# Layernorm statistics ahead of the condition's columns, w_attn split on VectorE alone, and identity products in TensorE's waits

## What was changed

- VectorE's program no longer handles the bias columns before the statistics of the first half; the reordering of the bias comes behind them, in mod_cols, and the bias columns are copied behind the modulation columns. TensorE transposes the bias after the modulation columns' products.
- ScalarE's split_attn stage is gone. VectorE makes both parts of w_attn, the pieces of q and k first, and TensorE's q and k stages wait for those pieces alone.
- The first h_T waits for each normalized tile instead of all four.
- TensorE's list puts one half's v before the modulation rows' products (m) and the other behind them: `TTqqmrjVVo` becomes `kkTTkkqqVmrVjo`.
- New on TensorE are products of the identity with itself, 128 x 128 in fp32, written to a part of PSUM that nothing reads: 10 before the condition's transposes, 7 before the modulation columns' products, and 11 stages (k) of 4 each: two before h_T, two behind it, five in a row behind the last proj (p), two more further on.

Lines that are only "..." are left out.

```diff
--- before.py
+++ after.py
@@ -29,6 +29,7 @@
 Q_PARTS = (0, 0, 1)
 K_PARTS = (0, 1, 0)
 ROW_TILE = 64
+WARM_STAGES, WARM_PRODUCTS = 11, 4
 
 
 ENGINES = ("pe", "act", "dve", "pool", "sp")
@@ -36,10 +37,10 @@
 STAGES = {
     "pe": {"s": "scores", "v": "values", "g": "gate", "h": "hq_T", "u": "up", "r": "row_max", "d": "down",
         "q": "qk", "w": "w_T", "T": "h_T", "p": "proj", "V": "v", "x": "xq_T", "c": "check", "m": "mod_rows",
-        "o": "rows_T", "j": "w_proj"},
+        "o": "rows_T", "j": "w_proj", "k": "warm"},
     "act": {"s": "scores", "g": "gate", "h": "hq_T", "r": "row_max", "y": "y_out", "a": "h_abs", "q": "qk",
         "v": "v_spread", "w": "w_T", "T": "h_T", "l": "ln2", "V": "v", "b": "w_abs", "x": "x_abs", "X": "xq_T",
-        "n": "ln1", "p": "split_attn"},
+        "n": "ln1"},
     "dve": {"g": "gate", "u": "up", "h": "hq_T", "r": "row_max", "y": "y_recip", "d": "down", "o": "h_round",
         "s": "h_scale", "q": "qk", "w": "w_T", "n": "y_norm", "T": "h_T", "l": "ln2", "t": "ln2_stats",
         "p": "proj", "W": "w_round", "c": "w_scale", "x": "x_quant", "X": "x_round", "Q": "xq_T",
@@ -55,13 +56,14 @@
 
 ORDER = {
     "pe": (
-        "TTqqmrjVVossqssvqssTTvrvsvssVssvsvrssvvqswssvqsvvrsswvsVsvsswvrvswssvsqsvsvsqsvssvsTwssvwTswvrwv"
-        "ssVVsvsqsvvssqwssvvswwwssvssvrspvvspssvsqsvssvsqsvssTxsvsvgurgvvssuTsgussgvvssVsvsvssuhssvxshvrv"
...
-        "grhhsvvsusvvsxdpvssgvsvuhvgsuhrvvssgsvvussvgsvusvvsdxvvhhgugdhuhgpugduxhhgugudhhgugudhhcdhhd"),
+        "kkTTkkqqVmrVjossqssvqssTTvrvsvssVssvsvrssvvqswssvqsvvrsswvsVsvsswvrvswssvsqsvsvsqsvssvsTwssvwTsw"
...
+        "svvsgrhhsvvsusvvsxdpvssgvsvuhvgsuhrvvssgsvvussvgsvusvvsdxvvhhgugdhuhgpkkkkkugdukxhhgugudkhhgugud"
+        "hhcdhhd"),
     "act": (
-        "pnTTqqnrVVvssvvsqsvqsTsTrsbssysssbrVssyssqsbqswrsssywVbssnsvrssbswysqswssbsqsssTswwsTsvwvvwbrssV"
+        "nTTqqnrVVvssvvsqsvqsTsTrsbssysssbrVssyssqsbqswrsssywVbssnsvrssbswysqswssbsqsssTswwsTsvwvvwbrssV"
...
@@ -226,12 +228,13 @@
 
     def qk_units():
         return [(u, ten) for u in range(CC) for ten in (1, 0)]
+    for i in range(WARM_STAGES):
+        add('pe', 0, 'warm', (i,))
     add('sp', 0, 'load_x', (0,))
     add('pool', 0, 'late_consts', (), [('pool', 0, 'ln1_stats', 0)])
     add('pool', 0, 'late_places', (), [('pool', 0, 'ln1_stats', 0)])
     add('dve', 0, 'mod_cols', (), [('dve', 0, 'ln1_stats', 0)])
-    add('act', 0, 'split_attn', (), [('sp', 0, 'load_x', 0)])
-    add('dve', 0, 'split_attn', (), [('act', 0, 'split_attn')])
+    add('dve', 0, 'split_attn', (), [('sp', 0, 'load_x', 0)])
 
 
     def front(b, hf):
@@ -672,7 +675,7 @@
                 if name in ("w_T", "h_T", "qk", "v", "proj", "xq_T", "gate", "up", "hq_T", "down")]
         ORDER = {use: i for i, use in enumerate(USES)}
 
-        SETUP = ("late_consts", "late_places", "split_attn", "mod_cols", "mod_rows", "rows_T", "w_proj",
+        SETUP = ("warm", "late_consts", "late_places", "split_attn", "mod_cols", "mod_rows", "rows_T", "w_proj",
                  "late_loads", "load_down", "store_rows", "w_scale", "w_abs", "w_round", "w_T", "w_fix", "check", "flag")
 
         def every_stage(stages, engine, first=0):
@@ -1175,18 +1178,6 @@
             act.wait_ge(loaded["c"], 16)
             nc.scalar.activation(cond_tanh, cond, ACT.Tanh, scale=0.5).then_inc(cond_tanhed, 1)
 
-            def by_place(w, cc):
-
-                return w[:, cc, 0:2 * C].rearrange("p (y d m) -> p y m d", m=NM, d=D)
-
-            def split_attn(n):
-                act.wait_ge(loaded["wattn"], 16)
-                for cc in range(CC):
-                    raw = raw_attn[:, cc, 0:2 * C].rearrange("p (y m d) -> p y m d", m=NM, d=D)
-                    nc.scalar.activation(by_place(wqkv[0], cc), raw, ACT.Copy).then_inc(attn_hi, 1)
-                    nc.scalar.activation(wqkv[0][:, cc, 2 * C:3 * C], raw_attn[:, cc, 2 * C:3 * C], ACT.Copy
-                                         ).then_inc(attn_hi, 1)
-
             def w_T(n, k):
                 wait_bank(act, written, 0, ("w_T", k))
                 i, cc, s = k // (2 * CC), (k // 2) % CC, k % 2
@@ -1339,7 +1330,7 @@
                                      ).then_inc(max_hi, 1)
 
             stages = {"w_abs": w_abs, "x_abs": x_abs, "h_abs": h_abs,
-                      "split_attn": split_attn, "w_T": w_T, "ln1": ln1, "h_T": h_T, "qk": qk, "v": v, "ln2": ln2,
+                      "w_T": w_T, "ln1": ln1, "h_T": h_T, "qk": qk, "v": v, "ln2": ln2,
                       "v_spread": v_spread_, "scores": scores, "y_out": y_out_, "xq_T": xq_T,
                       "gate": gate, "hq_T": hq_T}
             every_stage(stages, "act")
@@ -1358,27 +1349,31 @@
             dve.wait_ge(cond_multiplied, 1)
             made.add(nc.vector.tensor_copy(cond_T[:, :, :].rearrange("p c b -> p (c b)"), ps_cond))
 
-            dve.wait_ge(loaded["biases"], 2 * 16)
-            nc.vector.tensor_copy(bias_rows[:, 1, :].rearrange("p (y d m) -> p y m d", m=NM, d=D),
-                                  bias_rows[:, 0, :].rearrange("p (y m d) -> p y m d", m=NM, d=D)).then_inc(bias_made, 1)
-            dve.wait_ge(bias_multiplied, 1)
-            nc.vector.tensor_copy(bias_cols[:, :, :], ps_bias_cols).then_inc(bias_made, 1)
             def mod_cols_(n):
 
+                dve.wait_ge(loaded["biases"], 2 * 16)
+                nc.vector.tensor_copy(bias_rows[:, 1, :].rearrange("p (y d m) -> p y m d", m=NM, d=D),
+                                      bias_rows[:, 0, :].rearrange("p (y m d) -> p y m d", m=NM, d=D)).then_inc(bias_made, 1)
                 dve.wait_ge(cond_multiplied, 2)
                 nc.vector.tensor_copy(mod_cols[:, 0, :, :], ps_cols[:, 0, :, :]).then_inc(cols_made, 1)
                 nc.vector.tensor_scalar(mod_cols[:, 1, :, :], ps_cols[:, 1, :, :], 1.0, None, ALU.add
                                         ).then_inc(cols_made, 1)
+                dve.wait_ge(bias_multiplied, 1)
+                nc.vector.tensor_copy(bias_cols[:, :, :], ps_bias_cols).then_inc(bias_made, 1)
+
+            def attn_pieces():
+                for cc in range(CC):
+                    yield (raw_attn[:, cc, 0:2 * C].rearrange("p (y m d) -> p y m d", m=NM, d=D),
+                           *(w[:, cc, 0:2 * C].rearrange("p (y d m) -> p y m d", m=NM, d=D) for w in wqkv))
+                for cc in range(CC):
+                    yield (raw_attn[:, cc, 2 * C:3 * C], *(w[:, cc, 2 * C:3 * C] for w in wqkv))
 
             def split_attn(n):
-                dve.wait_ge(attn_hi, 2 * CC)
-                for cc in range(CC):
-                    raw = raw_attn[:, cc, 0:2 * C].rearrange("p (y m d) -> p y m d", m=NM, d=D)
-                    hi, lo = (w[:, cc, 0:2 * C].rearrange("p (y d m) -> p y m d", m=NM, d=D) for w in wqkv)
+                dve.wait_ge(loaded["wattn"], 16)
+                for i, (raw, hi, lo) in enumerate(attn_pieces()):
+                    nc.vector.tensor_copy(hi, raw).then_inc(attn_hi, 1)
+                    dve.wait_ge(attn_hi, i + 1)
                     nc.vector.tensor_tensor(lo, raw, hi.bitcast(F32), ALU.subtract).then_inc(attn_lo, 1)
-                    hi, lo = (w[:, cc, 2 * C:3 * C] for w in wqkv)
-                    nc.vector.tensor_tensor(lo, raw_attn[:, cc, 2 * C:3 * C], hi.bitcast(F32), ALU.subtract
-                                            ).then_inc(attn_lo, 1)
 
             def mod_rows(n):
 
@@ -1676,17 +1671,24 @@
 
         @block.tensor
         def _(pe):
+
+            def keep_warm(many):
+
+                for _ in range(many):
+                    nc.tensor.matmul(psS[:, 2, 0:P], ident[:, :], ident[:, :], start=True, stop=True)
+
+            def warm(n, i):
+                keep_warm(WARM_PRODUCTS)
+
             pe.wait_ge(consts_made, IDENT)
+            keep_warm(10)
             pe.wait_ge(cond_made, 2)
             for cc in range(CC):
                 last = nc.tensor.transpose(ps_cond[:, cc * B:(cc + 1) * B], cond_silu[:, cc * P:(cc + 1) * P],
                                            ident[0:B, 0:B])
             last.then_inc(cond_multiplied, 1)
-            pe.wait_ge(bias_made, 1)
-            for i in range(2):
-                last = nc.tensor.transpose(ps_bias_cols[:, i, :], bias_rows[:, i, :], ident[0:4 * CC, 0:4 * CC])
-            last.then_inc(bias_multiplied, 1)
             pe.wait_ge(cond_made, 3)
+            keep_warm(7)
             pe.wait_ge(loaded["mod_cols"], 16)
             for k in range(2):
                 for cc in range(CC):
@@ -1695,6 +1697,10 @@
                         last = nc.tensor.matmul(ps_cols[:, k, cc, :], raw_mod[:, ck, first:first + P],
                                                 cond_T[:, ck, :], start=(ck == 0), stop=(ck == CC - 1))
             last.then_inc(cond_multiplied, 1)
+            pe.wait_ge(bias_made, 1)
+            for i in range(2):
+                last = nc.tensor.transpose(ps_bias_cols[:, i, :], bias_rows[:, i, :], ident[0:4 * CC, 0:4 * CC])
```

(20 more changed lines are left out.)

## The program it belongs to

```python
def reference(x, w_attn, b_attn, w_proj, b_proj, w_gate, w_up, w_down, c, wmod):   # x: 16 x 1024 x 256
    sa, ca, ga, sb, cb, gb = silu(c) @ wmod            # six rows of 256 for each batch element
    ga, gb = sign(ga) * max(|ga|, 0.25), sign(gb) * max(|gb|, 0.25)
    h = layernorm(x) * (1 + ca) + sa
    q, k, v = split(h @ w_attn + b_attn)               # 16 heads of 16
    att = softmax(causal(q @ k.T / 4))
    x = x + ga * ((att @ v) @ w_proj + b_proj)
    h = layernorm(x) * (1 + cb) + sb
    # fp4_linear: both operands to FP4 (E2M1) with one scale per block of 16, then a product
    hidden = silu(fp4_linear(h, w_gate)) * fp4_linear(h, w_up)      # 704 wide
    return x + gb * fp4_linear(hidden, w_down)
```

## Where the time went without the edit

| | |
|---|---|
| median of 3 runs | 392.71 us (392.55 to 392.76) |
| the profiled execution: span of the slowest core | 389.7 us |
| spans of the eight cores | 386.6 to 389.7 us |
| busy: TensorE, VectorE, ScalarE, GpSimd | 87%, 71%, 65%, 53% of the span |
| TensorE's busy tenths in 40 slices | 0579989899999999999999999799999989768881 |
| TensorE's granted clock in tenths | 9996989999999999999999999999999999989996 |

### Profiler output for the unedited kernel

One profiled execution on the slowest core, in us unless ns is written; L12 is line 12 of the kernel. 1 busy time (PEld: TensorE's weight loads), 2 busy tenths in 40 slices (PEclk: granted clock), 3 DMA queues, 4 the chain that ended last, 5 costly groups with the idle time before them and its releaser, 6 DMA issues. The chain is left out here.

```text
span 389.7 us, 7802 instructions; the slowest of 8 cores (386.6 to 389.7 us)
## 1 busy us (share of the span) xinstructions
PE 339.5 (87%) x2591; PEld 227.5 (58%) x2591; DVE 276.3 (71%) x542; ACT 253.3 (65%) x390; POOL 205.9 (53%) x323
## 2 busy tenths in 40 slices
PE   0579989899999999999999999799999989768881
PEld 0559444444535474577657757576767657667650
DVE  4442359867966876564897949886989898689850
ACT  1433978999998998866768777378557684223220
POOL 8301644604143618673896596766666747462710
PEclk9996989999999999999999999999999999989996
DMA  6926244574363040236124422002002001100001
GB/s 174 299 75 140 62 131 95 113 191 85 115 156 94 12 109 3 50 64 149 46 61 100 104 62 49 9 4 61 5 4 76 3 9 33 32 1 28 2 29 34
DMA packets 27573, 27.95 MB, mean 72 GB/s; under 512 B 8678, under 2 KB 19588, under 8 KB 27524
## 3 DMA queue, kind: packets, MB, share of 16 engines
q1 hardware_dynamic: 27524, 27.36, 28.3%
HBM read 10.30 MB, written 2.11 MB: 32 GB/s over the span
## 5 line engine op out<-in xcount | busy, mean ns | idle before, releaser
L1279 ACT ACTIVATE prob<-psS 128x1024 f32<-128x1024 f32 (+2 forms) x160 | 146.1, 941 | 39.0 <-PE psY L1815 23.9
L1093 POOL TENSOR_SCALAR_AFFINE_SELECT prob<-prob 128x128 f32<-128x128 f32 (+1 forms) x176 | 64.5, 394 | 69.0 <-ACT prob L1279 68.4
L1752 PE MATMUL psW<-wgu,xqT 128*128 128x352 f32 x384 | 75.1, 339 | 11.1 <-DVE hqT L1602 5.0
L1815 PE MATMUL psY<-prob,v_ones 128*17 128x256 f32 (+1 forms) x960 | 79.9, 427 | 5.5 <-POOL prob L1093 5.0
L1752 PEld LDWEIGHTS psW<-wgu,xqT 128*128 128x128 f32 x384 | 61.8, 191 | 22.2 <-issue 10.5
L1795 PE MATMUL psS<-qst,kst 64*128 64x256 f32 (+1 forms) x480 | 67.2, 361 | 2.1 <-ACT prob L1279 1.1
L1795 PEld LDWEIGHTS psS<-qst,kst 64*128 64x128 f32 x480 | 37.3, 186 | 46.8 <-issue 27.5
L1815 PEld LDWEIGHTS psY<-prob,v_ones 128*17 128x17 f32 x960 | 18.6, 96 | 35.1 <-POOL prob L1093 13.1
L854 DVE SCALAR_TENSOR_TENSOR arena<-step,arena 128x704 f32<-128x704 bf16 (+1 forms) x22 | 25.4, 1155 | 10.1 <-ACT step L849 9.8
L1752 PE MATMUL psW<-hT,wqkv 128*128 128x512 f32 x96 | 28.8, 441 | 2.8 <-DVE hT L1478 2.8
L1150 POOL TENSOR_TENSOR arena<-arena,h_scales 128x64 f32<-128x64 f32 (+1 forms) x30 | 27.6, 919 | 2.4
(11 more groups left out here) (150 smaller groups left out, 507.7 us busy)
## 6 DMA issues: line engine op xcount, KB each, us to landing
kst<-parts_k SPq DMA_DIRECT2D x48, 128.0 KB, 2.4
qst<-parts_q SPq DMA_DIRECT2D x48, 128.0 KB, 2.5
x_norm<-x SPq DMA_DIRECT2D x4, 512.0 KB, 5.8
x_res<-x SPq DMA_DIRECT2D x8, 256.0 KB, 2.8
out<-x_res SPq DMA_DIRECT2D x8, 256.0 KB, 2.2
y_all<-y_raw SPq DMA_DIRECT2D x48, 32.0 KB
prob<-w_mod SPq DMA_DIRECT2D x1, 1024.0 KB, 13.1
rows<-mod_dram SPq DMA_DIRECT2D x4, 256.0 KB, 4.3
```

Source lines behind the costliest of these rows:

```text
L1093: ins = nc.gpsimd.affine_select(out=tile, in_=tile, compare_op=ALU.is_ge, fill=0.0, base=0, pattern=[[0, places], [1, P]], channel_multipl ...
L1279: nc.scalar.activation(weights(n, sg, g, kb, r), score_banks(n, sg, g, kb, r), ACT.Exp, scale=D ** -0.5).then_inc(exped, 1)
L1752: last = nc.tensor.matmul(out_ap, *((a, w) if weight_moves else (w, a)), start=(i == 0), stop=(i == len(todo) - 1))
L1815: last = nc.tensor.matmul(psY[j * M:j * M + D + 1, off:off + w], v_ones[:, kb, g * GH + j, :], weights(n, sg, g, kb, r)[:, t, i * w:(i + 1 ...
```

## Timing with the edit

Run time went down by 1.3%.

Measured side by side, the changed kernel took 387.02 us (median; 386.76 to 387.56) against 392.63 us for the kernel before: a ratio of 0.9866, with a 95% interval of 0.9844 to 0.9889. The change makes the kernel faster by 5.3 to 5.6 us.

What follows compares the result with a forecast made beforehand. TensorE was taken as bound at the start by the chain from the statistics to hT. The terms 1.8 + 1.3 + 1.0 + 0.3 = 4.4 us, less 0.6, gave 3.8 us: 388.9 us, range 386.3 to 392.0.

Steps and rivals of the forecast that it cites:

- The start of q and k: At the start: without the split on ScalarE the first q begins near 20.6 us instead of 22.4, 1.8 us gained.
- The speed of the first twelve products: First twelve q and k products: identity products may have TensorE at speed, up to 2.1 us, taken as 1.3.
- v ahead of the small products: One of the two v stages runs before the small products that precede the clock's fall: about 1 us.
- Near the end: Identity products fill the 5.02 us wait before twelve products: up to 1.5 us of TensorE's time, 0.3 counted.
- The carry: Behind the start, fixed stages and a busy TensorE carry most through; 0.6 us off for ScalarE and transfers.
- The way to the other side: Identity products delay the start by 3 us, overrun the end's wait by 1 to 2: about 394 us; slower, 0.11.

## Looking back

### Why the prediction was right in the main, and too small

The prediction was 388.9 us with a range of 386.3 to 392.0, faster; the kernel took 387.02 us against 392.63. Direction and range held. The gain was 5.6 us where 3.8 were forecast.

**The main cause** is the start, in two parts of about the same size. VectorE takes the first half's statistics before it deals with the bias, for whose transfer it had waited until 9.15 us, and TensorE fills its waits with identity products and runs the first q and k products at full rate. The whole change brings 5.3 us (ratio 0.9866). With only the bias put back ahead of the statistics, and the identity products still ahead of it on TensorE, the kernel took 389.36 us, 2.3 us of the gain gone. With only the identity products left out it took 389.51 us, 2.5 us of the gain gone, and 3.0 us was left (0.9924). So each part pays without the other. The identity products added to the kernel before brought nothing (0.9998), which the trace puts down to their place and slow pace: seven of them stood behind TensorE's wait for the bias and took 3.35 us, and q and k began 3.9 us later (24.73 us in the median of the cores instead of 20.83), more than the 2.2 us that the twelve products gave back. What is left without either part, 0.5 to 0.8 us if the two simply add, was not parted further. It holds the place of v, the split of w_attn, and the waits of the first transposes for one normalized tile each and of q and k for their own pieces of w_attn; these waits were never tried alone.

**The start of q and k** was forecast 1.8 us earlier, from 22.4 us on the slowest core. It was 2.2 us earlier in the median of the eight cores (20.83 to 18.60 us) and 3.1 on the slowest (22.41 to 19.34). The size was near, the reason partly wrong, so that the hit is in part luck. The forecast gave the gain to the split leaving ScalarE and bounded it by VectorE's 4.5 us of work on w_attn behind an arrival at 13.8 us; how 18.3 us becomes a start at 20.6 it doesn't say. But 13.8 us was the arrival on the slowest core: in the kernel before six of the eight cores had ScalarE's first piece started by 12.2 us, and their normalization began at 13.9 us all the same, right behind rstd, since the statistics were late (10.22 us). And with the leading part put back on ScalarE the kernel took 387.17 us, no measurable loss: the normalization then began 1.9 us later, but the transposes behind it stood behind identity products either way (14.35 and 14.32 us). In the changed kernel VectorE even waits 1.19 us for ScalarE after its own work on w_attn. What mattered is the statistics, which start at 6.6 to 8.0 us instead of 10.2. The forecast named them as movable, but gave them no part of the gain.

**The speed of the first twelve products** was the term that was mis-sized most: up to 2.1 us was seen in the rows, 1.3 was taken, and 2.2 came (5.20 to 3.04 us in the median of the cores, and 5.36 us without the identity products). The modulation columns' products also took 1.95 us instead of 3.57 on the slowest core, but the identity products behind them took that back: the transposes h_T began at 14.3 us in the median with them and at 12.5 without. The Trainium skill, "TensorE: Matmul & The Clock Gate", section "What's actually happening", states that "the default state is throttled, and activity releases the throttle". By that rule the slow pace is where a quiet TensorE starts; the trace agrees in the main: 455 ns a product (5.46 / 12) behind waits, 253 ns (3.04 / 12) behind identity products. But activity did not release it everywhere alike. On one core of the changed kernel the modulation columns' products still took 3.51 us behind seventeen identity products, and the eight identity products behind them 3.78 us instead of 2.05.

**v ahead of the small products** was forecast at 1.0 us. The v stages did get faster (1.59 + 2.91 us instead of 5.36 on the slowest cores), but the rows' transpose then waited 1.04 us for VectorE's column work, which v had covered before. The stretch from the first q to the first scores took 14.04 us with both v stages put back, in the median of the cores. It took 13.63 in the changed kernel, and 12.99 over the 32 cores of the four kernels with one v stage ahead and the identity products at the start. So the size lies between 0.4 and 1.0 us. The time of the kernel with v put back, 388.0 us, isn't to be told from the changed one's.

**Near the end** 0.3 us was forecast, of up to 1.5 us of TensorE's time, because VectorE is busy there. That cap was right and even generous: without the 28 late products the kernel took 386.39 us (0.9848, against 0.9866). In the changed kernel the twelve gate and up products behind the last proj took 2.15 us instead of 3.54, but the 24 further on started 16.95 us behind proj instead of 16.94. That VectorE sets the pace between them is read from TensorE's wait, which ends with VectorE's write of xqT in both kernels, and from VectorE's 14.69 us of work in 17 us, the same in both; it wasn't tried by making VectorE faster.

**The carry** was forecast at all but 0.6 us. In the median of the cores 5.1 us at the first scores became 4.6 at the last proj and 4.9 at the end, as the forecast's reason has it: a fixed list of stages on a TensorE that is hardly ever idle passes an earlier start on.

**The way to the other side**, identity products at a slow pace that delay the modulation columns and the transposes by 3 us or more, was told rightly. The kernel before with the identity products alone shows it (h_T at 20.0 instead of 16.05 us on core 0), on seven of its eight cores. It also happened in the changed kernel, on one core of eight: h_T began at 17.39 us and q and k at 22.00. In the five kernels that have the seven products ahead of the bias it was six cores of 40, with h_T at 17.3 to 17.5 us. On most cores it stayed small: without the identity products the first q and k products began at 17.68 us in the median instead of 18.60. The other half of it, the twenty late products overrunning their wait by 1 to 2 us, did not happen: on all eight cores they ended before the wait did.

What stays open: the place of the split may be worth some tenths of a us and that of v up to 1 us, which intervals of 0.9 to 1.8 us on either side don't resolve, why TensorE stays slow on some cores behind the same identity products isn't shown, and where 0.5 us goes between the first scores and the last proj wasn't followed.

### What to carry to other kernels

Look for what an engine waits on at the start before a chain that all else hangs on: here two small copies for the bias, with their waits, held the statistics back by 2.2 to 3.6 us and were worth 2.3 us of the whole time. Products that only keep TensorE going paid here where it stood waiting ahead of a critical stretch; where seven of them stood behind a wait that had already ended and ran at the slow pace, they took back all that the faster products gave (392.17 us against 392.71). A faster stretch of TensorE is worth nothing if the next stage waits for another engine, as near the end here: count from stage to stage, not by the product's own duration.

### What the runs showed of the hardware

The column of the granted clock said 1.00 over stretches in which the products ran at little more than half the rate. The stretches, with busy us of PE, PEld, DVE, ACT and POOL, the granted clock, DMA share and GB/s; first core 0 of the kernel without identity products, then the slowest core of the changed kernel:

```profile
18.00:23.00 5.00, 5.00 (x12) 3.94 (x13) 1.40 (x4) 0.69 (x1) 0.00 (x0) 1.00 0.60 176
```

```profile
19.00:22.00 3.00, 2.66 (x12) 2.19 (x13) 0.45 (x2) 0.69 (x1) 0.00 (x0) 1.00 0.88 255
27.50:30.50 3.00, 3.00 (x16) 3.00 (x16) 1.06 (x8) 1.13 (x3) 0.00 (x0) 0.50 0.93 197
```

Twelve products of 512 columns took 5.46 us in the first kernel and 3.04 us in the second, both at a shown 1.00. That is a factor of 1.80; the twelve gate and up products near the end took 3.86 us at a shown 0.50 without the late identity products and 2.15 us at a shown 1.00 with them, the same factor. The Trainium skill, "TensorE: Matmul & The Clock Gate", section "Seeing it yourself", warns that the recorded clock events aren't fully to be trusted; the durations here bear that out for the start of a program, before the first fall of the column. Later in the run the column and the durations go together: on the slowest core of the changed kernel v's twelve took 1.59 us before the modulation rows' small products and 2.91 us behind them, where the column shows 0.50.

The identity products don't keep the clock up through what follows. After the modulation rows' products, 4.21 us of two-column work, the slowest core of the changed kernel still ran at 0.50 from 30 to 40 us, where the slowest core before showed 0.62 and 0.70 in the two halves of that stretch. And its last twelve products, behind all the identity products, took 4.71 us, where the slowest core before had 3.02:

```profile
374.17 4.71 PE L1881 MATMUL psW<-x_norm,hq_odd 128*128 128x256 f32 x12 [0.68 <-ACT hq_odd L1314]
```

That happened on three of the eight cores of this run and on none of the kernel before. Over all profiled executions here it is 11 of 40 cores with the late identity products and none of 24 without. Against that, one group of 24 products at 364 us took 5.6 us on five cores before and 4.4 on all cores after: the late identity products shift where the slow stretch comes, and the sum is nil. From the last proj to VectorE's last instruction it took 44.89 us in the mean of the cores before, 44.81 in the changed kernel and 44.89 without the late products.
